# A decoder layer on eight cores: all front loads ahead of the relay transfers, with engine orders and PSUM banks laid out anew

## What was changed

SyncE issues thirteen loads in a row before its first relay: the row biases move up, and the loads of the two value weights and of the second context come ahead of `lay_k1(0)`. `lay_q1(0)` is issued from ScalarE's queue. Later in SyncE's list the output weights of cross attention, the two plain weights and the router come ahead of `load_experts(4)`. The order of the steps of every engine and the list of banks are laid out anew. Some steps change their engine: `order_keys(1)`, `copy_q2(1)`, `add_v1(1)` and `copy_biases(1)` run on VectorE, `copy_swapped` on ScalarE, `normalize3(2)`, `normalize3(3)` and `high_h3(2)` on VectorE. The arithmetic and the number of steps stay the same. The parts of the lists up to cross attention are shown; behind them the order changes in the same manner.

```diff
--- before.py
+++ after.py
@@ -29,24 +29,24 @@
 
 
 BANK_USERS = [
-    ("warm", 0, 0), ("turn_h1", 0, 1), ("k1", 0, 2), ("q1", 0, 3), ("turn_h1", 1, 4), ("turn_c", 0, 5), ("q1", 1, 6),
...
+    ("turn_c", 0, 7), ("biases0", 0, 0), ("q1", 1, 1), ("v2", 0, 2), ("v1", 0, 3), ("turn_h1", 2, 4), ("k2", 0, 5),
+    ("k1", 2, 7), ("q1", 2, 6), ("turn_c", 1, 0), ("turn_h1", 3, 1), ("s0", 0, 3), ("s1", 0, 4), ("s2", 0, 7),
+    ("s3", 0, 5), ("s4", 0, 6), ("s5", 0, 0), ("s6", 0, 2), ("s7", 0, 1), ("v1", 1, 3), ("q1", 3, 4), ("k1", 3, 6),
...
@@ -399,34 +399,33 @@
             load_x(1)
             load_weights("k1")
             load_column_biases()
+            load_row_biases()
             load_weights("q1")
             load_context(0)
             load_weights("k2")
             load_x(2)
             load_x(3)
-            load_row_biases()
-            lay_k1(0)
-            lay_q1(0)
             load_weights("v2")
             load_weights("v1")
+            load_context(1)
+            lay_k1(0)
             lay_k1(1)
             lay_q1(1)
             load_experts(0)
             load_experts(1)
             load_experts(2)
             load_experts(3)
+            lay_k1(2)
             lay_q1(2)
-            load_context(1)
-            lay_k1(2)
+            lay_q1(3)
             lay_k1(3)
-            lay_q1(3)
+            load_out2()
             load_plain()
-            load_out2()
+            load_router()
             load_experts(4)
             load_experts(5)
             load_experts(6)
             load_experts(7)
-            load_router()
             store(0)
             store(1)
@@ -546,65 +545,63 @@
                                       rsum2[:, n, :].unsqueeze(2).to_broadcast([P, HEADS, HD])).then_inc(r_spread[b], 1)
 
             make_ident()
-            clear_laid(1)
             clear_laid(0)
             make_numbers()
+            clear_laid(1)
             invert_deviation(1, 0)
             invert_deviation(1, 1)
             invert_deviation(1, 2)
             invert_deviation(1, 3)
-            clear_rsum()
-            residual1(0)
-            clear_v2(0)
-            order_keys(0)
             clear_v2(1)
             make_mask()
+            order_keys(0)
+            clear_v2(0)
+            split_experts_high(0)
+            residual1(0)
             residual1(1)
-            halve_mask()
-            split_experts_high(0)
+            split_experts_low(0)
+            clear_rsum()
             split_experts_high(1)
-            split_experts_low(0)
-            split_experts_low(1)
             split_experts_high(2)
             split_experts_high(3)
+            split_experts_low(1)
             split_experts_low(2)
-            order_keys(1)
             split_experts_low(3)
+            halve_mask()
             split_experts_high(4)
-            split_experts_low(4)
+            invert_deviation(2, 0)
             split_experts_high(5)
             split_experts_high(6)
-            invert_deviation(2, 0)
-            split_experts_high(7)
             normalize2(0)
+            split_experts_low(4)
             split_experts_low(5)
-            residual2(0)
             split_experts_low(6)
             invert_deviation(2, 1)
+            residual2(0)
+            normalize2(1)
+            split_experts_high(7)
+            residual2(1)
             split_experts_low(7)
-            normalize2(1)
-            residual2(1)
             invert_deviation(2, 2)
             normalize2(2)
+            spread_r(0)
             residual2(2)
-            spread_r(0)
             invert_deviation(2, 3)
...
@@ -745,15 +733,16 @@
                 nc.scalar.activation(r_exp[:, n, :], r_logits[:, n, :], ACT.Exp, bias=r_nmax[:, n:n + 1], accum_out=r_sum[:, n:n + 1])\
                     .then_inc(r_exped, 1)
 
+            copy_h1(1)
             copy_q1(0)
-            copy_c(0)
-            copy_biases(1)
+            lay_q1_act(0)
+            copy_k1(1)
             copy_biases(0)
-            copy_k1(1)
             copy_k2_even(0)
-            copy_h1(2)
+            copy_k1(2)
+            copy_c(1)
+            copy_h1(3)
             self_exps(0, 0)
-            add_v1(1)
             self_exps(0, 1)
             self_exps(0, 2)
             self_exps(0, 3)
@@ -761,50 +750,53 @@
             self_exps(1, 1)
             self_exps(1, 2)
             self_exps(1, 3)
+            copy_swapped()
             self_exps(2, 0)
             self_exps(2, 1)
             self_exps(2, 2)
             self_exps(2, 3)
             self_exps(3, 0)
+            copy_h2(0)
             self_exps(3, 1)
             self_exps(3, 2)
             self_exps(3, 3)
             cross_exps(0, 0)
             cross_exps(0, 1)
             cross_exps(0, 2)
-            copy_q2(1)
             cross_exps(0, 3)
-            copy_h2(2)
+            copy_turned(0, 1)
             cross_exps(1, 0)
...
@@ -1143,167 +1143,164 @@
                 nc.vector.scalar_tensor_tensor(out=to, in0=held(f"f{FUNITS - 1 + k}", n)[:, 0:D], scalar=r_c[:, n, e:e + 1],
                                                in1=to, op0=ALU.mult, op1=ALU.add).then_inc(added[n], 1)
 
+            make_zero()
             make_warm()
-            make_zero()
             make_halves()
             gather1(0)
             aggregate1(0)
             add_eps1(0)
+            gather1(1)
             normalize1(0)
-            gather1(1)
             aggregate1(1)
-            scale_biases()
+            add_eps1(1)
             copy_h1(0)
             make_k2_bias()
-            add_eps1(1)
+            scale_biases()
             normalize1(1)
+            copy_biases(1)
             copy_k1(0)
-            copy_h1(1)
+            copy_c(0)
             gather1(2)
             gather1(3)
+            aggregate1(2)
+            aggregate1(3)
+            add_eps1(2)
+            add_eps1(3)
             copy_q1(1)
-            aggregate1(3)
-            aggregate1(2)
-            add_eps1(3)
-            add_eps1(2)
             normalize1(2)
+            add_v1(0)
+            copy_h1(2)
             normalize1(3)
+            make_spreads()
             copy_k2_odd(0)
-            make_spreads()
-            add_v1(0)
-            copy_k1(2)
             copy_q1(2)
-            copy_h1(3)
             add_v2(0)
             self_max(0, 0)
             self_max(0, 1)
-            copy_swapped()
-            copy_k1(3)
-            copy_q1(3)
-            self_invert(0, 0)
             self_max(0, 2)
-            copy_c(1)
             self_max(0, 3)
             self_max(1, 0)
             self_max(1, 1)
             self_max(1, 2)
             self_max(1, 3)
-            add_v2(1)
+            add_v1(1)
+            copy_q1(3)
+            self_invert(0, 0)
+            copy_k1(3)
             self_invert(0, 1)
             copy_k2_even(1)
-            copy_w(0)
             copy_k2_odd(1)
             self_invert(1, 0)
+            add_v2(1)
+            copy_w(0)
             place_w(0)
+            order_keys(1)
+            self_invert(1, 1)
+            weigh_v(0)
             self_max(2, 0)
             self_max(2, 1)
-            weigh_v(0)
-            self_invert(1, 1)
+            copy_w(1)
             add_x1(0)
+            place_w(1)
             gather2(0)
-            copy_w(1)
             aggregate2(0)
             add_eps2(0)
+            self_max(2, 2)
             self_invert(2, 0)
...
@@ -1638,66 +1637,66 @@
             warm_up(3)
             warm_up(4)
             turn_h1(0)
+            spread_biases(1)
             project_k1(0)
+            turn_h1(1)
             project_q1(0)
-            turn_h1(1)
+            project_k1(1)
             turn_c(0)
+            spread_biases(0)
             project_q1(1)
-            spread_biases(1)
-            spread_biases(0)
-            project_k1(1)
-            project_k2(0)
-            turn_h1(2)
             project_v2(0)
             project_v1(0)
+            turn_h1(2)
+            project_k2(0)
             project_k1(2)
             project_q1(2)
+            turn_c(1)
             turn_h1(3)
             self_scores(0, 0)
+            self_scores(0, 1)
             project_v1(1)
+            project_q1(3)
+            project_k1(3)
+            project_k2(1)
+            project_v2(1)
+            self_weights(0, 0)
+            self_weights(0, 1)
+            self_weights(1, 0)
+            turn_w(0)
             swap_mask()
-            project_k1(3)
-            project_q1(3)
-            self_scores(0, 1)
-            turn_c(1)
-            self_weights(0, 0)
-            project_v2(1)
-            project_k2(1)
-            self_weights(0, 1)
-            turn_w(0)
+            spread_w(0)
             self_scores(1, 0)
-            self_weights(1, 0)
-            spread_w(0)
+            self_weights(1, 1)
             project_o1(0)
-            self_weights(1, 1)
+            turn_w(1)
             self_scores(1, 1)
-            turn_w(1)
```

(210 more changed lines are left out.)

## What the kernel has to compute

```python
x = x + self_attention(layernorm(x))          # 16 heads, softmax over the head axis of scores("neax,nebx->neab"), times V
x = x + cross_attention(layernorm(x), ctx)    # 16 heads of 16, |i - j| <= 64
x = x + experts(layernorm(x))                 # softmax router over 8 experts, the top 2, y = x @ expert
# self attention:  Q, K = (h @ Wq + bq) / 16, (h @ Wk + bk) / 16, both reshaped (not transposed) to (N, 16, 128, 16)
# A = softmax(einsum('neax,nebx->neab', Q, K), axis=2); Out = einsum('neab,neax->neax', A, V); Out.reshape(N, L, H) @ Wo + bo
# experts: out = ((x @ W[e] + prob[e]) * weight[e]).sum over the two chosen e
```

## The kernel as it stood

| | before |
|---|---|
| median of 3 runs | 112.5 us (112.43 to 112.69) |
| time of the profiled execution | 112.95 us |
| its span, slowest core (core 5); all cores | 111.2 us; 107.4 to 111.2 us |
| TensorE busy | 97.6 us (88%) |
| VectorE busy | 76.4 us (69%) |
| ScalarE busy | 63.3 us (57%) |
| GpSimd busy | 59.0 us (53%) |
| share of the chain that ended last: TensorE; DMA; GpSimd | 57%; 11%; 10% |

### Profiler output for the unedited kernel

How to read it: one execution, slowest core, us unless ns; L and a number is a source line. 1 busy time by engine, 2 the same in 40 slices (tenths; PEclk the granted TensorE clock), 3 DMA queues, 4 the chain that set the end, 5 groups by cost and what they waited for, 6 DMA issues and landing times.

```text
span 111.2 us, 2820 instructions; the slowest of 8 cores (107.4 to 111.2 us)
## 1 busy us (share of the span) xinstructions
PE 97.6 (88%) x914; PEld 78.3 (70%) x914; DVE 76.4 (69%) x251; ACT 63.3 (57%) x303; POOL 59.0 (53%) x82
## 2 busy tenths in 40 slices
PE   5959979999898796398999999999999999999930
PEld 4748657988685674175796879788987878888820
DVE  2546625484799759552999979989928873698451
ACT  0005651009599987993696999999893022316300
POOL 7520590799992059999408164212143289355730
PEclk9999999999999999959999999999999999999995
DMA  3792279936379850000000000000000100001011
GB/s 85 119 301 92 66 194 121 251 123 141 87 120 163 247 177 6 0 3 0 6 3 0 0 6 0 3 6 0 0 3 0 50 3 0 0 0 50 0 47 47
DMA packets 6736, 7.01 MB, mean 63 GB/s; under 512 B 961, under 2 KB 4801, under 8 KB 6722
## 3 DMA queue, kind: packets, MB, share of 16 engines
q1 hardware_dynamic: 6722, 6.83, 26.1%
HBM read 5.26 MB, written 0.52 MB: 52 GB/s over the span
## 4 chain that ended last, share of the span: by engine, by line
PE 57%; DMA 11%; POOL 10%; issue 6%; DVE 6%; SPq 4%; ACT 2%; POOLq 1%; DVEq 0%; ACTq 0%
PE bank L1616 14%; PE bank L1428 11%; DMA expert_raw<-experts 6%; PE bank L1451 5%; DMA bcol<-bias_col 4%; PE bank L1566 4%; PE bank L1597 3%; POOL y L499 3%; PE bank L1377 3%; PE bank L1548 3%; PE bank L1585 3%; POOL w_experts L484 3%; POOL h L524 2%; PE bank L1499 2%; PE bank L1471 2%
## 5 line engine op out<-in xcount | busy, mean ns | idle before, releaser
L702 ACT ACTIVATE e<-bank,nmax 128x128 f32<-128x128 f32 x64 | 22.8, 420 | 3.1 <-DVE nmax L1051 2.7
L1616 PE MATMUL bank<-w_experts,turned_h 128*128 128x512 f32 (+1 forms) x102 | 23.9, 386 | 0.0
L1616 PEld LDWEIGHTS bank<-w_experts,turned_h 128*128 128x128 f32 x102 | 18.0, 188 | 3.7
L519 POOL TENSOR_TENSOR rstd<-rstd,minus_half 128x1 f32<-128x1 f32 x12 | 6.7, 557 | 21.5 <-DVE rstd L832 21.5
L691 ACT ACTIVATE e<-bank,nmax 128x128 f32<-128x128 f32 x32 | 11.4, 419 | 10.6 <-DVE nmax L980 10.6
L702 ACT ACTIVATION_READ_ACCUMULATOR e<-bank,nmax 128x1 f32 x64 | 16.7, 260 | 0.0
L499 POOL TENSOR_TENSOR y<-y,scaled 128x256 f32<-128x256 f32 x14 | 10.4, 745 | 10.1 <-DVE y L1135 4.9
L1051 DVE TENSOR_REDUCE nmax<-bank 128x4 f32<-128x512 f32 x16 | 10.4, 683 | 2.5 <-PE bank L1557 2.5
L1135 DVE SCALAR_TENSOR_TENSOR y<-bank,r_c,y 128x256 f32<-128x256 f32 x16 | 7.6, 480 | 6.1 <-POOL y L499 5.9
L484 POOL TENSOR_TENSOR w_experts<-expert_raw,one 128x512 fp32r<-128x512 f32 x8 | 8.2, 1040 | 6.0 <-DMA expert_raw<-experts 6.0
L980 DVE TENSOR_REDUCE nmax<-bank 128x4 f32<-128x512 f32 x16 | 10.1, 680 | 0.8 <-PE bank L1487 0.8
(11 more groups left out here) (158 smaller groups left out, 226.7 us busy)
## 6 DMA issues: line engine op xcount, KB each, us to landing
expert_raw<-experts SPq DMA_DIRECT2D x8, 256.0 KB, 6.2
x_in<-x SPq DMA_DIRECT2D x4, 128.0 KB, 4.5
w_k<-w_split SPq DMA_DIRECT2D x2, 256.0 KB, 5.2
c_in<-ctx SPq DMA_DIRECT2D x2, 256.0 KB, 4.7
laid_keys<-keys SPq DMA_DIRECT2D x8, 64.0 KB, 3.2
laid_queries<-queries SPq DMA_DIRECT2D x8, 64.0 KB, 2.6
w_v<-w_split SPq DMA_DIRECT2D x2, 256.0 KB, 4.5
out<-y SPq DMA_DIRECT2D x4, 128.0 KB, 1.7
```

Source lines behind the costliest of these rows:

```text
L702: last = nc.scalar.activation(e2[at % SLOTS][:, k * TOK:(k + 1) * TOK], held(f"c{q}", n)[:, k * P:(k + 1) * P], ACT.Exp, bias=nmax2[:, n, ...
L1616: last = nc.tensor.matmul(to, turned_h3[n // PAIR][:, xp, c, n % PAIR * TOK:(n % PAIR + 1) * TOK], WE[:, wp, c * FUNITS + f, columns], sta ...
```

## Timing with the edit

The edit cost 1.0% of the run time.

The change made the kernel slower by 1.0%: the ratio to the kernel before is 1.0104, with a 95% interval of 1.0055 to 1.0153. The runs of the changed kernel that the ratio compares took 113.2 to 113.6 us, where the three of the table ahead took 112.43 to 112.69 us. Runs in which a whole die was slowed, or the whole run, are left out of the ratios and of the times and mean clocks told here, but the traces of the two kernels with added matmuls and of the one with the first relay ahead are of such runs.

The account below looks back on a forecast made before the run. The prediction took TensorE to bound the kernel, busy 97.6 of 111.2 us. It summed 1.9 us (closed wait) + 0.6 us (clock) - 0.5 us (VectorE) = 2.0 us less, 110.5 us, with a range of 108.3 to 113.2 us.

Parts of the forecast that it names:

- TensorE bounds the kernel: TensorE, busy 97.6 of 111.2 us, sets the time; gains come only where it idles or loses its clock.
- TensorE was nearly full from 8 us on: At 8 to 36 us, landing the value weights and second context earlier was said to bring little by itself.
- The second normalization of batch 0: On GpSimd, one low split (1.27 us) and one high split (1.04 us) move behind it; start about 2.3 us earlier.
- TensorE's wait of 1.94 us: TensorE's wait for the second normalization of batch 0 was to close, counted as 1.9 us won.
- the 1.9 us of the sum: The gain counted for closing TensorE's wait of 1.94 us for the second normalization of batch 0.
- Half of the 1.2 us of clock lost at 48 to 54 us: TensorE's clock, 0.80 of full speed behind the hole at 42 to 48 us; half counted back, 0.6 us.
- the old hole: TensorE at 42 to 48 us, busy 3.05 of 6 us, said to come from GpSimd waiting for the fifth expert.
- 0.6 us won: The gain counted for half of TensorE's clock loss at 48 to 54 us.
- The counterweight of 0.5 us for VectorE: Cost set for VectorE taking over the ordering of keys 1 and the value bias at 30 to 36 us.
- The strongest way to the other side: Last key relay 2 us later, fifth expert at 43 us or later, hole grows, 113.5 us; slower by over 0.2%: 0.23.
- this rival: The strongest way to the other side: later last key relay and fifth expert, 113.5 us; slower by over 0.2%: 0.23.

## Review

### Why the prediction was wrong

The prediction was 2.0 us less, 110.5 us; the change cost 1.0%.

The main cause of the measured outcome is a wait that the change creates and the half clock behind it. The plain weights (output projection of self attention, and query of cross attention) are issued behind the last relay and, since the change, also behind the output weight of cross attention. Before, both had landed 0.9 to 3.3 us ahead of their use. After, TensorE was ready for them earlier (at 36.3 instead of 38.3 us on core 5) and they landed later (at 38.6 instead of 37.3 us), and it idled 2.30 us for them on core 5 and 0.69 to 1.96 us on six others. On five cores the clock was 0.50 to 0.59 of full speed in the stretch of 42 to 48 us behind it, the lower of the clock's two levels, 1.2 GHz, for most of it. With only those two loads moved ahead of the relays of batches 2 and 3, the changed kernel took 0.968 of the time of the kernel before, 109.2 to 110.1 us. With only their old place ahead of the cross-attention weight given back, it took 0.983.

That the clock and not only the wait is at work was shown by putting matmuls on zeros into the wait: 2 us of added work brought the runs from 113.2 to 113.6 us down to 111.6 to 112.1 us, and the mean clock of the cores from 0.965 to 0.986. The Trainium skill, in "TensorE: Matmul & The Clock Gate", section "HAM oscillation — how this bites in real kernels", tells of the same mechanism, waits for DMA data after which the next work starts at half clock. The traces here agree on the mechanism, with 0.59 of full speed on core 5 behind its wait, while cores 0 and 7 waited 0.84 and 0.69 us and kept the full clock. The waits in the example of that section are of about 3 to 5 us; here the five cores that lost their clock had waited only 1.22 to 2.30 us.

It is not the only loss of clock. The slowest core of the profiled execution, core 1, ran at 0.50 once before, at 24 to 30 us, behind another wait; cores 2, 4 and 5, which fell only behind the wait for the plain weights, ended at 108.7 to 109.9 us, below the 111.2 us of the slowest core before, and core 1 at 111.8 us. In that execution it took both dips on one core to end later than before.

Point by point:

- "TensorE bounds the kernel, so the change can only win where TensorE idles or loses its clock" was right. That TensorE was nearly full from 8 us on, so that earlier landings of the front loads would bring little, was mis-judged: it had 0.1 to 1.4 us of idle time from 8 to 18 us before and none after. With the first relay put back ahead of the value weights and the second context, the changed kernel took 1.028 instead of 1.010, since TensorE idled up to 2.51 us for the value weights.
- The second normalization of batch 0 would start 2.3 us earlier, as one low and one high split of expert weights move behind it, and TensorE's wait of 1.94 us for it would close. This missed in part. It started 1.9 us earlier on core 5 (44.09 instead of 46.02 us), but at 46.86 us on the slowest core, where the fifth expert landed at 41.3 instead of about 40 us. The 1.94 us were those of one core, the others had 0.78 us or less; on the three cores that kept their clock after the change the wait was still 0.85 to 1.87 us. So no run shows the 1.9 us of the sum as won there.
- Half of the 1.2 us of clock lost at 48 to 54 us would come back. This is the step that failed. The sum took the old hole away and looked at no other: it never asked when the first output projection would now want its weights, although the diff moved a 256 KB load ahead of them. Instead of 0.6 us won, core 5 lost about 3.4 us of clock (granted 0.85 and 0.59 in two stretches of 6 us), and core 1 ran at 0.50 in the stretches of 24 to 30 and of 42 to 48 us.
- The counterweight of 0.5 us for VectorE was a guess that no run tested alone.
- The strongest way to the other side was named as the last relay going out 2 us later, with the fifth expert landing at 43 us or later, and 113.5 us. The time is close, and a later relay was part of it (the copy of its queries came at 30.42 instead of 28.76 us on the slowest cores), but what cost the time was not the fifth expert, which GpSimd began to split at 37.3 to 41.4 us. It was the plain weights, issued ahead of it. That the time of this rival fits is in part luck.
- The order itself was a gain, but not by the mechanism that was forecast. Cores that kept their clock ended at a median of 105.3 us after the change, five of them in three runs, and at about 108.5 us before. These are chosen by their clock, so the difference of some 3 us is no clean measure; that the single move of the plain weights made the whole kernel 3.2% faster than before is. The gain that the traces place stands at the front: in the median of the cores TensorE began the first scores 1.5 us earlier than before.

What stays open is how the dip of cores 1 and 6 at 24 to 30 us, behind a wait of TensorE for a PSUM bank of the first scores, could be avoided at a profit. Core 6 waited 1.38 us there and lost its clock, core 0 waited as long and kept it. Two more matmuls on zeros raised the mean clock to 0.993, but the time did not fall with it (0.995 against 0.989, intervals overlapping). Open is also how much of the wait for the plain weights would go with a semaphore for each of the two loads: the projection waited for both and reads only the first, which by the trace had landed on core 5 at 35.2 us, before TensorE was ready.

### What to carry to other kernels

When an engine's work is brought forward, list for each load the new time at which it is first wanted, and compare it with its place in the transfer queue: a load that landed in time before can become the longest wait without being slower. Look too at what a wait counts: here one semaphore for two loads made a projection wait for a weight that it does not read. Read a hole on every core before it goes into a sum: the wait of 1.94 us that the forecast closed stood on one core of eight. Where TensorE bounds the kernel, price a wait ahead of it not by its length alone but with the slower matmuls behind it, and look at every core, since the time goes by the one that loses its clock. A good place for a load belongs to one order of the work: the move that gained 4.2% here lost 3.4% in the order before.

### What the runs showed of the hardware

A wait of 2.30 us, in work that has other short gaps around it, was followed on core 5 by a granted clock of 0.85 in the stretch of the wait and of 0.59 in the next 6 us, so one short wait was paid for over several us. The length of a wait alone did not decide it: two cores waited 1.38 us at the same place, and one fell to half clock while the other kept its clock. Cores that ran the same program went apart: the last of the same two loads landed between 36.3 and 40.6 us, three of eight cores kept the full clock, and the spans of one execution lay between 105.1 and 111.8 us. Adding work in place of waiting made the kernel faster, 111.6 to 112.1 us against 113.2 to 113.6 us. At half clock a group of eight matmuls of 128x256 took 3.46 us where it takes 1.89 us at full clock.
